# Reordering the late norm, the late projection and two interleaved units in a token, mixer and expert kernel

## The edit

It has these parts:

1. Token block, POOL: of the doubling of `rot` for layers 1 to 3, the step from 16 to 32 moves from ahead of the last row's power into the layers' block, ahead of its first `row_rstd`.
2. Token block, DVE and ACT: `turns_of(q + 1)` for q = 1, 2 goes ahead of `tables(q)` and waits only for the three sines that read the turns and for the absolute values; ACT computes the third sine ahead of the cosines.
3. Token block, PE and ACT: the projections of the text rows go from behind expansions 3 and 7 to behind expansion 7 and behind the last one; ACT moves both behind the last tokens.
4. Layers, PE: in turn 0 half of the late projection goes behind the first transposition.
5. Layers, even turns: on ACT the variance of the second unit goes behind the mixer gate, on DVE the copy and normalization of the second unit go behind `turned_y`.
6. Layers, odd turns: on ACT `scaled_second` goes ahead of `variance(0)`; on PE two pieces of `hidden` instead of one go ahead of the mixer unit's transposition.

```diff
--- before.py
+++ after.py
@@ -312,7 +312,7 @@
         assert POWERS[ONE] == 1
         TURN_STEPS = 2
         MOVES = 2 * P // NB
-        TRIGS, SIN_MADE, TRIG2_MADE = 6, 1, 3
+        TRIGS, SIN_MADE, TURNS_READ, TRIG2_MADE = 6, 1, 3, 4
         TABLES = 2
         LEVELS = slice(0, NA + NB1)
         LAST = slice(NA + NB1, NJ)
@@ -456,7 +456,7 @@
             double(pool, step, rot, rotation_products, slice(0, EARLY_LAYERS), EARLY, SEQ // 4)
             first_states()
             row_rstd(0, slice(0, BATCH))
-            double(pool, step, rot, rotation_products, slice(EARLY_LAYERS, DEPTH), EARLY, SEQ // 8)
+            double(pool, step, rot, rotation_products, slice(EARLY_LAYERS, DEPTH), EARLY, 2 * EARLY)
             row_rstd(1, slice(BATCH, BATCH + 1))
 
         @block.vector
@@ -474,7 +474,8 @@
             def turns_of(q):
 
                 if q > 0:
-                    dve.wait_ge(trig_made, TRIGS * q)
+                    dve.wait_ge(trig_made, TRIGS * (q - 1) + TURNS_READ)
+                    dve.wait_ge(abs_made, q)
                 if q == 2:
                     dve.wait_ge(powers_moved, 1)
                 dve.tensor_tensor(turns[:], small[:, RHO, q * H_CHUNK:(q + 1) * H_CHUNK].unsqueeze(2).to_broadcast([P, H_CHUNK, NJ]),
@@ -617,8 +618,10 @@
                 dve.scalar_tensor_tensor(place(hc, i), of, rstd[:, i:i + 1], bin_row[:, 0:DIM], ALU.mult, ALU.add).then_inc(items_made, 1)
 
             for q in range(N_CHUNK):
+                if 0 < q < N_CHUNK - 1:
+                    turns_of(q + 1)
                 tables(q)
-                if q + 1 < N_CHUNK:
+                if q == 0:
                     turns_of(q + 1)
                 for n in range(q * PER_CHUNK, (q + 1) * PER_CHUNK):
                     expand(n)
@@ -679,12 +682,12 @@
                 every = slice(0, P)
                 sine(sin[:], every, LEVELS)
                 sine(trig2[RE], RE, LAST, -1.0)
+                sine(trig1[IM], IM, LAST)
                 act.activation(size_of_turn[:], turns[:], ACT.Abs).then_inc(abs_made, 1)
                 act.wait_ge(abs_made, q + 1)
                 cosine(trig2[IM], IM, LAST)
                 cosine(cos, every, LEVELS)
                 cosine(trig1[RE], RE, LAST)
-                sine(trig1[IM], IM, LAST)
 
             def move_tokens(g):
 
@@ -735,13 +738,12 @@
                     sines(q + 1)
                     move_tokens(group)
                     group += 1
-                    if q == 2:
-                        for i in range(BATCH):
-                            move_projected(i)
                 else:
                     act.activation(warm[:], half_pi[:], ACT.Silu)
             for g in range(group, len(GROUPS)):
                 move_tokens(g)
+            for i in range(BATCH):
+                move_projected(i)
             for k in range(2):
                 act.wait_ge(stats_made, 2 * BATCH + k + 1)
                 act.activation(row[:, TILE_OF[BATCH], 512 * k:512 * (k + 1)],
@@ -820,8 +822,9 @@
             center_bin()
             for n in range(N_BLOCK):
                 expand(n)
-                if n in (3, 7):
-                    project(0 if n == 3 else 1)
+                if n == 7:
+                    project(0)
+            project(1)
             pe.wait_ge(dve_tables, TABLES * N_CHUNK)
             pe.wait_ge(k_moved, MOVES * len(GROUPS))
             for k in range(2):
@@ -1138,6 +1141,7 @@
                         (slice(2, DEPTH), SEQ // 4, SEQ // 2)],
                     1: [(slice(1, 2), SEQ // 2, SEQ), (slice(2, 3), SEQ // 2, SEQ)],
                     2: [(slice(3, 4), SEQ // 2, SEQ)]}
+            double(pool, step, rot, rotation_products, slice(EARLY_LAYERS, DEPTH), 2 * EARLY, SEQ // 8)
             for i in range(UNITS):
                 one, two = halves(i)
                 if first_leads(i):
@@ -1338,7 +1342,7 @@
                     if one >= BATCH:
                         copy_first(one)
                     normalize(0, one)
-                if two is not None:
+                if two is not None and not first_leads(i):
                     copy_second(two)
                     normalize(1, two)
                 if not first_leads(i):
@@ -1357,6 +1361,9 @@
                 dve.tensor_tensor(turned_y, y.unsqueeze(1).to_broadcast([P, 2, SEQ]), rot[:, :, l], ALU.mult).then_inc(turned_y_made, 1)
                 if i == 0:
                     late_row_moments()
+                if two is not None and first_leads(i):
+                    copy_second(two)
+                    normalize(1, two)
                 for part in range(2):
                     dve.wait_ge(turned_y_made, one + 1)
                     dve.tensor_tensor_scan(gain[:, part], rate[:, l:l + 1].to_broadcast([P, SEQ]), turned_y[:, part],
@@ -1513,12 +1520,12 @@
                 early, opening, between, closing = HIGHS[i]
                 if first_leads(i):
                     variance(0, one)
-                    if two is not None:
-                        variance(1, two)
                     if i == 2:
                         move_weights(2 + i)
                     highs_of(early)
                     mixer_gate(one, l)
+                    if two is not None:
+                        variance(1, two)
                     highs_of(opening)
                     if i == 0:
                         for h in range(HALVES):
@@ -1536,12 +1543,12 @@
                     if i > 1:
                         hidden_silu(two - 1, [FC - 1])
                     highs_of(early)
-                    variance(0, one)
                     if i == 1:
                         for k in (2, 3):
                             move_weights(k)
+                    scaled_second(two)
+                    variance(0, one)
                     highs_of(opening)
-                    scaled_second(two)
                     highs_of(between)
                     hidden_silu(two, [0])
                     mixer_gate(one, l)
@@ -1650,11 +1657,12 @@
                         mm = pe.transpose(late_rows_ps[h][:, c * P:(c + 1) * P], late_kT[:, h * per + c], ident[:])
                     mm.then_inc(late_rows_turned, 1)
 
-            def late_project():
-
-                for c in range(KC):
+            def late_project(chunks):
+
+                for c in chunks:
                     mm = pe.matmul(late_proj_ps, late_kT[:, c], winc[:, c], start=(c == 0), stop=(c == KC - 1))
-                mm.then_inc(late_projected, 1)
+                if chunks[-1] == KC - 1:
+                    mm.then_inc(late_projected, 1)
 
             def wide(x_hi_c, x_lo_c, at, start, stop, several, x_lo_at=None):
 
@@ -1766,7 +1774,7 @@
                 if i == 0:
                     first_of(0)
                     late_turn()
-                    late_project()
+                    late_project(range(KC // 2))
                 for k in {1: (2, 3), 2: (4,)}.get(i, ()):
                     center_weights(k)
                 if first_leads(i):
@@ -1774,6 +1782,8 @@
                         keep_clock(3, 6)
                     turn_normal(0, one)
                     state_before_mix(one)
+                    if i == 0:
+                        late_project(range(KC // 2, KC))
                     if two is not None:
                         turn_normal(1, two)
                         state_before_back(two)
@@ -1785,9 +1795,9 @@
                     state_before_back(two)
                     if i == 1:
                         pe.wait_ge(weights_made, 3 + i)
-                    hidden(two, [0])
+                    hidden(two, range(2))
                     turn_normal(0, one)
-                    hidden(two, range(1, FC))
+                    hidden(two, range(2, FC))
                     back(two)
                     state_before_mix(one)
                 if i == 0:
```

## What the kernel has to compute

```python
h = s4d_kernel(log_dt, x, B, inv_A_real, A_imag, 1024)      # (16, 128, 1024) tokens, 64 complex states each
h = concatenate([h, txt], axis=1)                           # (16, 256, 1024)

def attn(x):                                                # on layernorm(h)
    h = einsum('blv,dv->bld', x, Win) + bin                 # 1024 -> 128
    for l in range(4):
        y = silu(layernorm(h, ln1_w[l], ln1_b[l]))
        y = sconv(y, phazor[l], last_conv[l])               # a complex scan along the sequence
        h = h + y * sc_lin[l]                               # the mixer half
        y = layernorm(h, ln2_w[l], ln2_b[l])
        y = silu(einsum('bld,fd->blf', y, W1[l]) + b1[l])   # 128 -> 512
        h = h + einsum('blf,df->bld', y, W2[l]) + b2[l]     # the hidden half
    return einsum('bld,vd->blv', layernorm(h, lnl_w, lnl_b), Wout) + bout   # 128 -> 1024

h = h + attn(layernorm(h))
h = h + ffn(layernorm(h))        # base 1024 x 1024 product, plus the low-rank part of 2 of 8 experts, rank 16
```

## Where the time went without the edit

| what | value |
|---|---|
| time, median of 3 runs | 212.46 us (212.33 to 224.9) |
| profiled execution | 212.71 us, span 210.9 us |
| spans of the 8 cores | 208.5 to 210.9 us |
| busy share of the span | PE 84%, PEld 74%, DVE 66%, ACT 56%, POOL 59% |
| first block | to 67.6 us |
| turns of the layers | 67.6 to about 134 us |
| expert stage | about 134 us to the end |

### Profiler output for the unedited kernel

The page is one execution under the profiler, slowest core; times in us unless marked ns, Lnnn a source line. Parts: engine busy times, 40 slices in busy tenths (PEclk is TensorE's granted clock), DMA queues, the critical chain, the costliest instruction groups (busy, mean ns, idle before and its releaser), DMA issues.

```text
span 210.9 us, 3505 instructions; the slowest of 8 cores (208.5 to 210.9 us)
## 1 busy us (share of the span) xinstructions
PE 177.8 (84%) x1125; PEld 155.8 (74%) x1125; DVE 140.0 (66%) x321; ACT 118.3 (56%) x306; POOL 125.2 (59%) x212
## 2 busy tenths in 40 slices
PE   0017599999874989998898898899999999999994
PEld 0017499999864977776786687698788888888983
DVE  0899999898995553797777758477746724814503
ACT  2999887989662168888678787754340040012000
POOL 3875999889986768697653678275390500410400
PEclk9999679999998599999999999999999999999999
DMA  4698000000000980037462000000002002001102
GB/s 86 128 288 308 8 2 3 0 0 3 0 0 0 232 275 9 10 134 221 154 162 116 0 0 2 3 0 2 3 0 99 0 0 103 0 0 58 45 0 101
DMA packets 4530, 13.47 MB, mean 64 GB/s; under 512 B 928, under 2 KB 1568, under 8 KB 4256
## 3 DMA queue, kind: packets, MB, share of 16 engines
q1 hardware_dynamic: 4512, 13.25, 20.7%
HBM read 11.15 MB, written 2.10 MB: 63 GB/s over the span
## 4 chain that ended last, share of the span: by engine, by line
PE 54%; POOL 4%; ACT 3%; DVE 3%; issue 3%; POOLq 0%
PE banks L1666 27%; PE banks L1638 6%; PE banks L1626 6%; PE banks L1594 3%; POOL l_rstd L1085 3%; PE banks L1709 2%; PE banks L1577 2%; ACT squares L1406 2%; PE banks L1693 2%; PE banks L1656 2%; PE banks L1604 2%; DVE xn L1187 1%; PE banks L1707 1%; PE banks L1615 1%; PE banks L1650 1%
## 5 line engine op out<-in xcount | busy, mean ns | idle before, releaser
L1666 PE MATMUL banks<-wf,x_hi 128*128 128x512 f32 (+1 forms) x144 | 36.6, 374 | 0.0
L773 PE MATMUL k_ps<-xs,ys 128*128 128x128 f32 (+1 forms) x248 | 30.2, 284 | 1.5 <-DVE xs L593 0.9
L773 PEld LDWEIGHTS k_ps<-xs,ys 128*128 128x128 f32 x248 | 29.7, 200 | 1.9 <-issue 1.7
L1115 POOL TENSOR_TENSOR row<-row,kT 128x1024 f32<-128x1024 f32 x4 | 9.6, 2398 | 34.5 <-DVE conv_im L1261 34.5
L1666 PEld LDWEIGHTS banks<-wf,x_hi 128*128 128x128 f32 x144 | 24.9, 188 | 4.5
L1085 POOL TENSOR_TENSOR l_rstd<-var,minus_half 128x2 f32<-128x2 f32 x18 | 12.7, 708 | 18.7 <-ACT squares L1406 18.7
L1666 PE MATMUL banks<-wf,x_lo 128*128 128x512 f32 (+1 forms) x72 | 20.9, 369 | 0.0
L1626 PE MATMUL banks<-y2l,w 128*128 128x256 f32 x64 | 16.9, 390 | 2.8 <-ACT y2l L1444 2.3
L1406 ACT ACTIVATE squares<-banks,eps_part 128x128 f32<-128x128 f32 x36 | 12.9, 364 | 10.0 <-PE banks L1638 4.5
L406 POOL TENSOR_TENSOR ys<-w_im,n 128x512 f32<-128x512 f32 x16 | 17.1, 1070 | 0.3
L1453 ACT ACTIVATE s<-banks,b_sb 128x256 f32<-128x256 f32 x32 | 14.1, 474 | 3.1 <-PE banks L1626 3.1
(11 more groups left out here) (228 smaller groups left out, 441.4 us busy)
## 6 DMA issues: line engine op xcount, KB each, us to landing
wf_raw<-in_experts SPq DMA_DIRECT2D x6, 708.0 KB, 5.6
out<-row SPq DMA_DIRECT2D x7, 256.0 KB, 2.1
w_raw<-in_experts SPq DMA_DIRECT2D x2, 708.0 KB, 4.6
row<-in_txt SPq DMA_DIRECT2D x2, 512.0 KB, 8.8
w<-in_w_t SPq DMA_DIRECT2D x1, 1024.0 KB, 11.3
w_raw<-in_w_n SPq DMA_DIRECT2D x1, 1024.0 KB, 13.1
kT<-in_row_bias SPq DMA_DIRECT2D x2, 512.0 KB, 9.5
win_sb<-in_win_n SPq DMA_DIRECT2D x1, 512.0 KB, 5.4
```

Source lines behind the costliest of these rows:

```text
L773: mm = pe.matmul(to, y[:, r, part, h:h + 2].rearrange("p h b c -> p (h b c)"), x[:, r, h:h + heads].rearrange("p h b a -> p (h b a)"), sta ...
L1666: mm = pe.matmul(dst, x, w, start=(start and k == 0), stop=(stop and k == 2))
```

## Measured

Slower: a run takes 4.1% more time than it did.

The changed kernel takes 221.0 us (221.02 to 221.09) against 212.4 us: a ratio of 1.041, 95% interval 1.038 to 1.044, slower. Forecast were 215.4 us, with a range up to 218.7 us. (Runs in which cores had a lower granted clock than in the others, 224.9 and 225.7 us before and 229.3 to 231.1 us after, are left out of these figures.) The profiled execution took 221.02 us, its slowest core 219.2 us.

What follows compares the result with a forecast made beforehand. Token building to 67.6 us, then to about 134 us a serial chain through two alternating units on ACT, POOL, DVE and PE; 212.5 - 2.0 - 0.5 - 1.5 + 6.9 = 215.4 us, 8 in 10 between 211.3 and 218.7.

Steps and rivals of the forecast that it cites:

- the even turns: Layers, even turns: second unit's variance on ACT starts 1.5 us later behind the mixer gate; DVE and PE follow.
- the start: Layers' start and unit 0: gains of 2.0 us, 0.5 us and 1.5 us, 4.0 us in all.
- DVE's wait for the last power: End of token stage: last item waits 1.94 us for POOL's power, which comes about 1.7 us earlier without the rotation.
- the gain of about 1 us in the token chunks: Token stage: DVE works on next turns instead of waiting 0.52 us; after the moved projection some 0.3 us is left.
- The clock in unit 0: Unit 0: with PE's idle stretch shorter the clock may stay full, worth up to 2.5 us, counted as 1.5 us.
- the split of the late projection: Unit 0, PE: half of the 3.59 us late projection moves behind the first transposition, 0.5 us gained.
- the odd turns: Layers, odd turns: scaling goes ahead of first unit's variance, 0.9 us later; 0.5 us reaches PE's last matmuls.
- The sum: Layers' turns: a pair costs 2.0 us; three pairs and the last odd turn add 6.9 us.

## Looking back

### Why the prediction had the direction right and the size wrong

**The main cause.** In the even turns of the layers the second unit's normalization was put behind the first unit's mixer gate, on ACT (its variance) and on DVE (its copy and product). PE then waits over 2 us for it, on the slowest core twice with its clock halved afterwards. With the even turns' order alone put back the kernel took 213.0 us instead of 221.0; with both orders put back 209.9 us, against 212.4 us before the change. (A turn is here the time from the end of one unit's mix on PE to the end of the next unit's, and unit 0's time is that from the layers' start to its mix.)

**Right in sum: the start.** The forecast gave the start of the layers and unit 0 a gain of 4.0 us in all, and on the slowest cores unit 0's mix ended 4.0 us sooner (74.58 instead of 78.59). Its parts were off and cancelled, which is luck; over the eight cores the mean is 3.2 us (74.3 instead of 77.5).

- The layers were to start 2.0 us sooner. On the slowest cores they started 1.0 us sooner, at 66.6 us; over the eight cores it is 1.6 us (mean 66.4 instead of 68.0). DVE's wait for the last power fell from 1.94 to 0.58 us, near what was forecast, and with the rotation step put back ahead of that power the start was 1.5 us later. Of the gain of about 1 us in the token chunks the slowest cores show nothing: DVE's last expansion began at 57.75 us, against 57.80 before. But that core was the earliest of the eight before the change; the mean went from 58.2 to 57.5 us. The last chunk started 8.8 us after the one before it instead of 9.6, and an earlier chunk gave some of it back, where ACT now waited for PE's products, 0.75 and 1.02 us.
- The clock in unit 0 was given 1.5 of a possible 2.5 us, and the split of the late projection 0.5. On the slowest core PE's idle stretch ahead of the layers fell from 2.74 to 1.40 us, the granted clock stayed at 1.00 (2.4 GHz) instead of falling to 0.50 (1.2 GHz), and unit 0 took 7.96 instead of 10.93 us, 3.0 us less. That is the clock alone: on the one core of the kernel before whose clock stayed at 1.00, unit 0 took 7.98 us with the late projection unsplit, so the split gave nothing that shows.

**Left out: what turn 1 takes back.** The forecast ended the gain of the clock with unit 0. But in turn 1 POOL's line was then full of rotations: the power of unit 0 began at 76.37 us, straight behind them, while the squares that it needs had ended at 75.43.

```profile
76.37 0.71 POOL L1088 TENSOR_TENSOR l_rstd<-var,minus_half 128x2 f32<-128x2 f32 x1 [0.18 <-POOL rot L114]
```

The slow unit 0 had hidden this. Before the change turn 1 took 8.75 us behind a unit 0 of 10.93 us, and 9.36 us behind the one of 7.98 us. With both orders put back, unit 0 at 7.97 us, it took 9.52. So 0.6 of these 0.8 us come from the faster unit 0, and the moved rotation step has only 0.1 to 0.2. For moving it the kernel gained: with both orders put back it took 209.9 us, and with this step back in the token block as well 211.9.

**Right: the mechanism and size of the even turns at full clock.** The forecast said that the second unit's variance can hardly start before the gate has run, 1.5 us later, and that DVE's normalization, PE's hidden matmuls and the mix follow. Turn 6, which ran at full clock, took 7.07 instead of 5.67 us: 1.4 us. The chain of work that ended last shows it. Before the change, in turn 4:

```profile
102.80 0.24 issue
103.04 0.55 ACT squares L1406 x3
103.59 0.07 issue
103.66 0.70 POOL l_rstd L1085
104.36 0.02 issue
104.39 0.44 DVE xn L1187
104.82 0.04 issue
104.87 0.45 PE banks L1604 x2
```

and after it:

```profile
106.34 0.28 PE banks L1611 x2
106.63 0.02 issue
106.65 0.02 ACT banks L1431
...
107.11 0.81 ACT squares L1413 x4
107.92 0.07 issue
107.99 0.70 POOL l_rstd L1088
108.69 0.02 issue
108.72 0.44 DVE xn L1191
109.15 0.04 issue
109.20 0.44 PE banks L1611 x2
110.35 2.86 PE banks L1633 x6
```

Before, the squares started with the end of the mix (102.74 us). After, the first unit's transposition and gate come into the chain ahead of them, and the transposition of the second unit starts 3.5 us after the mix (109.20 - 105.67) instead of 2.1 (104.87 - 102.74). The Trainium skill, in "PSUM — Partial Sum Buffer", section "Engine vs sequencer instructions", has it that the queues of ScalarE, VectorE and GpSimdE are strictly first in, first out; the trace agrees: ACT idled 1.27 us ahead of the gate, in the last 1.0 us of it with the squares ready behind it.

The forecast put it down to ACT, with DVE following. That is only half of it: either order makes most of the cost alone, ACT's all 1.4 us of turn 6 and DVE's 1.1 (7.06 and 6.82 us against 5.67). With ACT's order put back by itself the kernel took 218.4 us, with DVE's by itself 221.2, with both 213.0. In turn 6 the second normalization started 2.80, 3.04 and 1.64 us after the last mix, and 3.05 us in the changed kernel.

**Wrong: the step from PE's longer wait to its price.** The forecast counted every even turn at the added length of the chain and kept the matmuls at their old durations. Turns 2 and 4 took 4.2 and 2.8 us more, not 1.5. PE had waited 2.36 and 2.15 us for DVE, the granted clock then fell to 0.50, and in turn 4 six hidden matmuls took 2.92 instead of 1.56 us, on the path that sets the end. With eight idle matmuls put into these waits the clock stayed at 1.00, turns 2 and 4 took 8.02 and 7.08 us instead of 10.44 and 8.43, and the kernel 218.0 us instead of 221.0. The loss of clock is 3.0 us of the time. The forecast had used this very effect for the gain in unit 0, and did not ask whether its own longer waits would bring it back.

The clock's fall was not certain either. PE waited 2.15 us in turn 6 of the changed kernel's slowest core, as in turn 4, and the clock stayed at 1.00. Over its eight cores, with the same waits to 0.03 us, turn 2 took 8.0 us on three, 9.0 to 9.7 on three and 10.44 on two, turn 4 kept its 7.1 us on three, and turn 6 its 7.1 us on six. The time of the kernel is that of the slowest core, on which two of three turns were hit. The Trainium skill, in "TensorE: Matmul & The Clock Gate", section "What's actually happening", says that a monitor of how busy the array has lately been sets the clock to one of two levels, and that it runs free of the kernel's start; by that the same wait may cost in one turn and not in another, and these turns agree.

**Right in turns 3, 5 and 7, under-sized in turn 1: the odd turns.** Forecast was a delay of 0.9 us for the first unit's variance, and in turn 3 it came 0.87 us later (3.12 us after the mix instead of 2.25). It was counted at 0.5 us where another turn followed and at 0.9 in turn 7, so 1.9 us for turns 3, 5 and 7; they took 0.72, 0.51 and 0.76 us more, 2.0 us. Turn 1 took 1.99 us more instead of 0.5: 1.2 us by the order (10.74 to 9.50 us when the odd order was put back), the other 0.8 by POOL's rotations, as above.

**The sum.** Forecast for turns 1 to 7: 6.9 us. Measured: 12.4 us. Of the missing 5.5 us the clock has 3.8 in turns 2 and 4 by their lengths, turn 1 has 1.5, and the other turns together 0.2. By the time of the whole kernel the clock has only 3.0, since turn 3 took 10.40 instead of 9.91 us when the clock was kept. Why turn 2 took 1.8 us more even at full clock, and turns 4 and 6 only 1.4, is not shown.

### What to carry to other kernels

When two chains share engines that work in order, an instruction put behind another inherits that one's wait. "The leading unit first" pays only if the leader is ready when its turn comes; here ACT stood idle for 1.3 us until its gate was ready, and the other unit's squares, ready 1.0 us sooner, stood behind it. If two engines are reordered alike, undoing one can show little: here each of them held the chain nearly as long by itself, and only both together freed it.

A longer wait of PE has two prices, the wait and the clock behind it. Forecast both, and put a few idle matmuls into the wait to tell them apart: here 3.0 us of the 8.6 us were clock.

A change in several parts can hide a gain: without the two orders this one is 1.2% faster than the kernel before.

Compare all cores of the two executions before naming a cause from the slowest ones. Here the slowest core before was the one with the earliest start and the longest unit 0, and it hid both the gain in the token chunks and what POOL's rotations cost behind a fast unit 0.

### What the runs showed of the hardware

- A wait of 2.15 to 2.36 us on PE halved the granted clock in two turns and not in a third, on the same core of the changed kernel. On another of its cores it did so in none of the three.
- Ahead of the layers of the kernel before, PE was idle for 2.60 to 2.77 us on all cores. On the core with 2.74 us the clock stood at 0.50 behind it and unit 0 took 10.93 us; on a core with 2.60 us it stood at 1.00 and unit 0 took 7.98 us, while others with 2.60 us took 9.6 us.
- With the rotation step back in the token block, PE was idle for 3.27 us ahead of the layers. Its first two matmuls after it, at 68.87 us, took 0.74 us, nearly the 0.67 us at full clock, while the next eight took 1.91 us instead of 1.04. What a wait costs may show some matmuls after it.
- Filling the wait in turn 2 with eight matmuls of the identity, 1.95 us of them, kept the clock at 1.00 on all eight cores, at no cost for the chain: the wait that was left was 0.59 us, and the turn took 8.02 us, as on the cores whose clock stayed up without them (8.01 and 8.02 us).
